# A five-stage graph network on one core: the seams between the stages, and how dst rows are fetched

## The diff under test

- In SAGE0, SAGE1 and GCN GpSimd no longer waits, after its last gather, for the last round to be normalised (or transposed) before the first scatter; each scatter still waits for its own parked round.
- In REL the loads of sums follow the rounds that have landed, as in the other stages; rows can be loaded ahead of the end of the edge stage. GpSimd reports each landed round.
- The `dst` rows are fetched straight into `parked`, with indices straight from `dst_i`, in unrolled code; two copies per round are gone, and a landing is waited for three rounds later instead of one. The last four of the 49 rounds are fetched at the start of ATT's edge stage.
- `rowsg`, the table between SAGE0 and SAGE1, has rows of 128 instead of 132 values; its loads and stores are dense.
- The tables `attsums` and `rows1` are zeroed in 24 steps of double size instead of 49.

```diff
+    LATE = 4
-    rowsg = nc.dram_tensor("rowsg", (N, W), fp32, kind="Internal").ap()
+    rowsg = nc.dram_tensor("rowsg", (N, D), fp32, kind="Internal").ap()
...
-        ZROUND = (PAD + 1) // (ROUNDS * P)
+        ZSTEPS = ROUNDS // 2
+        ZROUND = (PAD + 1) // (ZSTEPS * P)
...
                 elif phase == REL:
                     sp.wait_ge(s_zero_sums, 16 * ZERO_COUNT)
                     sp.wait_ge(s_zero_tables, 16 * ZEROED_TABLES)
-                    for b in range(2):
-                        sp.wait_ge(scattered[b].sem, parity_first(1, b) * 16 * TPR)
-                elif phase == SAGE0:
                     sp.wait_ge(s_due, 1)
...
-                    sp.dma_start(x_data(phase, g) if phase == REL else x_rows(phase, g), ...)
+                    sp.dma_start(x_data(phase, g) if phase in (REL, SAGE1) else x_rows(phase, g), ...)
...
-                    if phase in CHASED:
+                    if phase in SEG_PHASES:
                         gate(sp)
-                        base = rounds_landed.credit + parked_before(phase)
-                        due = sp.value_load(due_i[0:1, CHASED.index(phase), at(g)], min_val=base, max_val=base + ROUNDS)
+                        base = rounds_landed.credit + seg_index(phase) * ROUNDS
+                        due = sp.value_load(due_i[0:1, seg_index(phase), at(g)], min_val=base, max_val=base + ROUNDS)
                         sp.wait_ge(rounds_landed.sem, due)
...
-                                 out_data(phase, g) if phase == GCN else out_rows(phase, g)).then_inc(stored[s].sem, 16)
+                                 out_data(phase, g) if phase in (SAGE0, GCN) else out_rows(phase, g)).then_inc(stored[s].sem, 16)
...
+                def rel_landed(r):
+                    b = r.mod(2)
+                    pool.wait_ge(scattered[b].sem, scattered[b].after(r.div(2), parity_first(seg_index(phase), b)))
+                    pool.sem_inc(rounds_landed.sem, 1)
...
+                def fetch_dst(r):
+                    if phase == REL:
+                        gate(pool)
+                        need = pool.value_load(need_i[0:1, r:r + 1], min_val=1, max_val=GROUPS)
+                        pool.wait_ge(rows_stored.sem, need)
+                        gate(pool)
+                    for j in range(TPR):
+                        t = r * TPR + j
+                        pool.indirect_dma_start(
+                            out=parked[:, t, :], out_offset=None, in_=rows1[:, :],
+                            in_offset=bass.IndirectOffsetOnAxis(ap=dst_i[:, t:t + 1], axis=0),
+                            bounds_check=bound, oob_is_err=False).then_inc(fetched[r % 4].sem, 16)
+
+                def dst_landed(r):
+                    pool.wait_ge(fetched[r % 4].sem, (r // 4 + 1) * 16 * TPR)
+                    pool.sem_inc(dst_parked.sem, 1)
+
+                def late_dst(r):
+                    if r.i is None and r.offset < LATE:
+                        fetch_dst(ROUNDS - LATE + r.offset)
+                    if r.i is None and r.offset < LATE + 3:
+                        dst_landed(ROUNDS - LATE - 3 + r.offset)
...
-                                     (lambda r: gather(r, range(2, 4)), 0), (lambda r: add_pair(r, 1), 4)],
+                                     (lambda r: gather(r, range(2, 4)), 0), (late_dst, 0), (lambda r: add_pair(r, 1), 4)],
                               ROUNDS, GOT, behind=GOT)
                 elif phase == REL:
-                    run_steps(pool, [(gather, 0), (scatter, 3 + extra(phase))], ROUNDS, 2, behind=1)
+                    run_steps(pool, [(gather, 0), (scatter, 3 + extra(phase)), (rel_landed, 5 + extra(phase))], ROUNDS, 2, behind=1)
                 else:
                     run_steps(pool, [(gather, 0)], ROUNDS, GOT, behind=GOT)
-                    if phase == SAGE1:
-                        pool.wait_ge(turned.sem, turned.credit + (seg_index(phase) + 1) * ROUNDS)
-                    else:
-                        pool.wait_ge(h_ready.sem, h_ready.credit + normalised_before(phase) + ROUNDS)
-                    gate(pool)
                     for r in range(ROUNDS + 2):
...
-                def fetch_dst(r):
-                    b = r.mod(2)
-                    nc.gpsimd.tensor_copy(didx[:, b, :], dst_i[:, bass.ds(r.scaled(TPR), TPR)])\
-                        .then_inc(didx_ready.sem, 1)
-                    gate(pool)
-                    need = pool.value_load(need_i[0:1, bass.ds(r.scaled(1), 1)], min_val=1, max_val=GROUPS)
-                    pool.wait_ge(rows_stored.sem, need)
-                    pool.wait_ge(didx_ready.sem, didx_ready.after(r))
-                    pool.wait_ge(dst_parked.sem, dst_parked.before(r, 2))
-                    gate(pool)
-                    for j in range(TPR):
-                        pool.indirect_dma_start(
-                            out=got[:, b, j, :], out_offset=None, in_=rows1[:, :],
-                            in_offset=bass.IndirectOffsetOnAxis(ap=didx[:, b, j:j + 1], axis=0),
-                            bounds_check=bound, oob_is_err=False).then_inc(fetched[b].sem, 16)
-
-                def park_dst(r):
-                    b = r.mod(2)
-                    pool.wait_ge(fetched[b].sem, fetched[b].after(r.div(2)))
-                    gate(pool)
-                    nc.gpsimd.tensor_copy(parked[:, bass.ds(r.scaled(TPR), TPR), :], got[:, b, :, :])\
-                        .then_inc(dst_parked.sem, 1)
...
-                    run_steps(pool, [(fetch_dst, 0), (park_dst, 1)], ROUNDS, 2, behind=2)
+                    nc.gpsimd.memset(parked[:, TILES - 1, :], 0.0).then_inc(s_padded, 1)
+                    pool.wait_ge(s_padded, 1)
+                    for r in range(ROUNDS - LATE):
+                        if r >= 3:
+                            dst_landed(r - 3)
+                        fetch_dst(r)
```

More of the change, by code:

```diff
@@ L228, in gnn_stack_kernel @@
         due_rounds = sb("due_rounds", [P, 1])
-        due_f = sb("due_f", [P, len(CHASED)])
-        due_i = sb("due_i", [1, len(CHASED), P], i32)
+        due_f = sb("due_f", [P, len(SEG_PHASES)])
+        due_i = sb("due_i", [1, len(SEG_PHASES), P], i32)
         zero_at = early(1)
@@ L239, in gnn_stack_kernel @@
         gidx = sb("gidx", [P, GOT, TPR], i32)
-        didx = sb("didx", [P, 2, TPR], i32)
         sidx = sb("sidx", [P, GOT, TPR], i32)
@@ L329, in gnn_stack_kernel @@
         s_gate = sem("s_gate")
+        s_padded = sem("s_padded")
         gidx_ready = Signal(sem("gidx_ready"), 1)
@@ L336, in gnn_stack_kernel @@
         gathered_c = [Signal(sem(f"gathered_c{b}"), 16 * TPR) for b in range(GOT)]
-        fetched = [Signal(sem(f"fetched{b}"), 16 * TPR) for b in range(2)]
-        didx_ready = Signal(sem("didx_ready"), 1)
-        dst_parked = Signal(sem("dst_parked"), 1, 2)
+        fetched = [Signal(sem(f"fetched{b}"), 16 * TPR) for b in range(4)]
+        dst_parked = Signal(sem("dst_parked"), 1)
         rows_stored = Signal(sem("rows_stored"), 1)
@@ L371, in gnn_stack_kernel @@
         a_acc = Signal(sem("a_acc"), 64)
-        credited = [counts_taken, dst_parked, rounds_landed, h_ready, turned, ht_ready, htm_ready, y_ready, eq_ready, msg_ready, seg_done, seg_out,
+        credited = [counts_taken, rounds_landed, h_ready, turned, ht_ready, htm_ready, y_ready, eq_ready, msg_ready, seg_done, seg_out,
                     a_h, a_turned, a_ht, a_qkv, a_q, a_logit, a_exp, a_res, a_sum, a_out, a_eq]
@@ L485, in x_data @@
         def x_data(phase, g):
-            return dense(g.mod(8)) if phase == REL else x_rows(phase, g)[:, :, 0:D]
+            return dense(g.mod(X_SLOTS.get(phase, 8))) if phase in (REL, SAGE1) else x_rows(phase, g)[:, :, 0:D]
         def x_cols(phase, g, c):
@@ L503, in out_data @@
         def out_data(phase, g):
-            return dense(RING - 4 + g.mod(4)) if phase == GCN else out_rows(phase, g)[:, :, 0:D]
+            return dense(RING - 4 + g.mod(4)) if phase in (SAGE0, GCN) else out_rows(phase, g)[:, :, 0:D]
         def x_landed(eng, phase, g):
@@ L545, in gnn_stack_kernel @@
         ZERO_COUNT = ZPARTS + (1 if ZLEFT_A else 0) + (1 if ZLEFT - ZLEFT_A else 0)
-        ZEROED_TABLES = 2 * (ROUNDS + 1)
-        ZROUND = (PAD + 1) // (ROUNDS * P)
-        assert 0 < PAD + 1 - ROUNDS * ZROUND * P <= P
+        ZSTEPS = ROUNDS // 2
+        ZROUND = (PAD + 1) // (ZSTEPS * P)
+        ZTAIL = PAD + 1 - ZSTEPS * ZROUND * P
+        ZEROED_TABLES = 2 * (ZSTEPS + 2)
+        assert ZTAIL // P and ZTAIL % P
         @block.sync
@@ L581, in zero_tables @@
                                  zeros[:, 0:ZROUND * W]).then_inc(s_zero_tables, 16)
-            run_steps(sp, [(zero_tables, 0)], ROUNDS, 1)
+            run_steps(sp, [(zero_tables, 0)], ZSTEPS, 1)
             for table in (attsums, rows1):
-                sp.dma_start(table[ROUNDS * ZROUND * P:PAD + 1, :], zeros[0:PAD + 1 - ROUNDS * ZROUND * P, 0:W])\
+                sp.dma_start(table[ZSTEPS * ZROUND * P:PAD + 1 - ZTAIL % P, :].rearrange("(p r) c -> p (r c)", p=P),
```

(18 more changed lines are left out.)

## The computation

```python
edge_index = jnp.stack([src, dst])
h = jnp.maximum(_layernorm(x, axis=-1), 0.0)
x = x + _L0_gnn_ref(h, ...)   # REL:  relu(segment_sum(h[src] @ W[type], dst) + h @ W_loop + b)
h = jnp.maximum(_layernorm(x, axis=-1), 0.0)
x = x + _L1_gnn_ref(h, ...)   # ATT:  4 heads; q of src rows, k and v of dst rows; summed by src
h = jnp.maximum(_layernorm(x, axis=-1), 0.0)
x = x + _L2_gnn_ref(h, ...)   # SAGE0, SAGE1: x @ W_self + mean(x[src]) @ W_neigh + b, then layer norm
h = jnp.maximum(_layernorm(x, axis=-1), 0.0)
x = x + _L3_gnn_ref(h, ...)   # GCN:  degree-normalised sum of (h @ W)[src], with self loops
```

## Baseline

| | |
|---|---|
| median of 3 runs (lowest to highest) | 4878.1 us (4876.57 to 4878.93) |
| profiled execution, its own time | 4884.65 us |
| its span | 4882.9 us |
| TensorE matmul busy | 2811.4 us (58%) |
| VectorE busy | 2507.4 us (51%) |
| GpSimd busy | 2441.1 us (50%) |
| ScalarE busy | 1948.1 us (40%) |
| moved by DMA | 638.77 MB, mean 131 GB/s |
| mean granted TensorE clock | 0.804 |

### One profiled run, no edit

How to read it: one execution, slowest core, us unless ns; L and a number is a source line. 1 busy time by engine, 2 the same in 40 slices (tenths; PEclk the granted TensorE clock), 3 DMA queues, 4 the chain that set the end, 5 groups by cost and what they waited for, 6 DMA issues and landing times.

```text
span 4882.9 us, 81866 instructions
## 1 busy us (share of the span) xinstructions
PE 2811.4 (58%) x19724; PEld 2458.8 (50%) x19724; DVE 2507.4 (51%) x11513; ACT 1948.1 (40%) x5393; POOL 2441.1 (50%) x2379
## 2 busy tenths in 40 slices
PE   4888888775666530056711575666128857750288
PEld 4788876664555530055610354665017646640277
DVE  5666658884555438823300685232019864430298
ACT  1222227664444421145510684232016645540287
POOL 4565544667888864455477003545750025557400
PEclk9999999997777765579855897887559978875599
DMA  7333327872333339811121694111129951111298
GB/s 287 134 116 115 114 101 232 239 239 61 41 41 41 41 72 315 292 47 39 31 72 61 209 283 136 35 34 46 55 74 327 315 173 38 37 53 59 86 280 262
DMA packets 336602, 638.77 MB, mean 131 GB/s; under 512 B 62000, under 2 KB 90832, under 8 KB 335208
## 3 DMA queue, kind: packets, MB, share of 16 engines
q1 hardware_dynamic: 241758, 502.00, 31.6%
q0 software_dynamic: 90944, 133.85, 12.4%
q10 hardware_dynamic: 3786, 1.65, 0.1%
HBM read 371.35 MB, written 277.50 MB: 133 GB/s over the span
## 4 chain that ended last, share of the span: by engine, by line
PE 18%; another core or an unknown queue 17%; issue 10%; ACT 9%; DVE 4%; SPq 4%; DMA 1%; ACTq 0%; POOL 0%; DVEq 0%; POOLq 0%
PE bank L1210 6%; ACT n_h L1043 5%; PE bank L1206 3%; PE bank L1194 3%; PE bank L1286 2%; PE bank L1176 2%; PE bank L1146 1%; DVE out_stats L1661 1%; SPq L647 1%; ACT e_h L921 1%; DVE out_mv L1668 1%; DMA ring<-sums 1%; ACT out_sd L1082 1%; SPq L630 1%
## 5 line engine op out<-in xcount | busy, mean ns | idle before, releaser
L749 POOL DMA_INDIRECT got<-rows,gidx x588 | 602.4, 1024 | 716.4 <-DMA rows<-ring 354.4
L784 POOL DMA_INDIRECT sums<-parked,last_i x588 | 571.5, 972 | 234.7 <-issue 179.1
L958 ACT ACTIVATE psum_out<-bank 128x132 f32<-128x132 f32 x784 | 219.7, 280 | 938.2 <-PE bank L1210 466.6
L1286 PE MATMUL bank<-ident,n_h 128*128 128x128 f32 x1176 | 202.5, 297 | 656.3 <-ACT n_h L1043 458.5
L1210 PE MATMUL bank<-psum_out,eq 128*128 128x132 f32 x1568 | 388.4, 333 | 230.9 <-issue 125.0
L1043 ACT ACTIVATE n_h<-ring 128x128 f32<-128x128 f32 x1176 | 482.3, 482 | 75.5 <-DVE ring L1717 43.8
L1311 PE MATMUL bank<-ring,ident 128*128 128x128 f32 x2352 | 470.9, 282 | 49.0 <-issue 49.0
L1286 PEld LDWEIGHTS bank<-ident,n_h 128*128 128x128 f32 x1176 | 130.3, 146 | 716.2 <-ACT n_h L1043 507.3
L749 POOL DMA_INDIRECT got<-rowsg,gidx x196 | 195.6, 998 | 469.8 <-DMA rowsg<-ring 293.3
L1057 ACT ACTIVATE n_ht<-bank 128x512 f32<-128x512 f32 x294 | 175.5, 597 | 635.6 <-remote 471.2
L1191 PE MATMUL bank<-parked 128*128 128x128 f32 x3136 | 411.9, 287 | 18.8 <-issue 10.7
(11 more groups left out here) (181 smaller groups left out, 7220.6 us busy)
## 6 DMA issues: line engine op xcount, KB each, us to landing
ring<-sums SPq DMA_DIRECT2D x392, 264.0 KB
ring<-rows SPq DMA_DIRECT2D x392, 264.0 KB, 4.5
rows<-ring SPq DMA_DIRECT2D x294, 264.0 KB
attsums<-parked SPq DMA_DIRECT2D x49, 528.0 KB
rows<-parked SPq DMA_DIRECT2D x49, 528.0 KB
ring<-attsums SPq DMA_DIRECT2D x98, 264.0 KB
rowsg<-ring SPq DMA_DIRECT2D x98, 264.0 KB
ring<-rowsg SPq DMA_DIRECT2D x98, 264.0 KB
```

Of the source, the lines that this page charges most:

```text
L749: pool.indirect_dma_start(out=got[:, b, j, 0:width], out_offset=None, in_=table[:, :], in_offset=bass.IndirectOffsetOnAxis(ap=gidx[:, b, j ...
L784: pool.indirect_dma_start(out=sums[:, :], out_offset=bass.IndirectOffsetOnAxis(ap=last_i[:, t:t + 1], axis=0), in_=parked[:, t, :], in_off ...
L1286: last = nc.tensor.transpose(bank[b][:, k * P:(k + 1) * P], rows, ident[:, :])
```

## Expected

The prediction took GpSimd's queue of indirect DMAs to set the order where the change acts. Gains of 48 (scatters), 10 (REL's seam), 15 (late fetches) and 4 (narrower table) sum to 77 us, so 4801 us, range 4755 to 4860.

## Timing with the edit

Run time went up by 0.64%.

The changed kernel takes 4913.85 us (median of 10 runs, 4897.09 to 4930.45), the kernel before beside it on the same chip 4879.13 us (10 runs). The ratio is 1.0064, with a 95% interval of 1.0047 to 1.0080: 0.64% slower. The profiled execution of the changed kernel took 4923.73 us, its span is 4922.0 us.

What follows compares the result with a forecast made beforehand.

Steps and rivals of the forecast that it cites:

- 48 us net: SAGE0, SAGE1 and GCN: gain from earlier scatters, up to 51.9 us, less 4 us for overlap the first groups lose.
- starting them earlier shifts everything behind them: SAGE0, SAGE1, GCN: the scatters' end releases a node stage, so an earlier start gains up to 51.9 us in sum.
- The rival: Last four edge rounds crawl beside scatters, covered node groups are lost: 4910 us; slower by over 0.2% had chance 0.08.
- 84 us lost in node groups: Three scatter stages: about ten groups a stage, 2.8 us each, no longer done under cover, 84 us lost.
- 25 us in REL's nodes: REL's node stage: the lockstep of GpSimd and the stores may lengthen by 0.5 us per round, 25 us more.
- the vanished copies: REL's node stage: copies partly beside the wait for SyncE's report, counted against the added due-value reads as zero.
- The late fetches: Last four fetch rounds leave the tail ahead of ATT's first gather: about 21 us, counted as 15 us gained.
- ATT's filling hides most: Start of ATT: its filling hides most of the about 21 us of moved fetch rounds, so 15 us is counted.
- REL's seam: Between REL's edge and node stages: rows and sums loaded ahead take away about 10 us of filling.
- The narrower `rowsg`: Table between SAGE0 and SAGE1: saves 3% of one transfer in three or four, about 4 us.

## Looking back

### Why the prediction was wrong

**The main cause.** The prediction had it that the scatters' end releases each node stage, so that starting the scatters 13.7 to 21.7 us earlier moves everything forward, 52 us at most and 48 us net. It missed that step, "starting them earlier shifts everything behind them". With the waits gone the first scatter comes 1.3 us after the last gather, but the last five or six edge rounds are then not yet parked. They crawl while GpSimd issues scatters back to back: the last one is parked 270 to 275 us after the first scatter, where it was 8 to 10 us. The gaps ahead of the scatters shrink by 50.9 us in the three stages, and the scatter stages grow by 82.0 us (from 751.3 to 833.3 us), because the last scatters need the last rounds. GpSimd idles either way: 21.74, 13.66 and 16.47 us ahead of the scatters before, and 20.85, 27.30 and 23.72 us just ahead of the last rounds' scatters now. What follows the last scatter is 17.2 us shorter. With the waits alone taken out of the kernel before, the time ratio was 0.9999 (0.9982 to 1.0015): a forecast gain of 48 us that was not there. With the waits put back into the changed kernel the ratio to the kernel before was 1.0032 (1.0015 to 1.0048), measured on another chip than the 1.0064. So the first part of the change brought nothing. Why the kernel came out slower, and not the same, shows in the 39.1 us between the two traces: gaps, scatter stages and what follows them make 13.9 us; REL and ATT make 16.2 us, since REL's node stage grew by 22.3 us and ATT's edge stage by 23.1 us, for only 29.8 us gained ahead of them; 9.2 us more in the gathers are within what such sums vary by.

**How one reads it.** The view of the longest waits, in 2460 to 2700 us of the changed kernel, has the edge tail's engines waiting for one another (us in total, times, longest):

```profile
ACT psum_out L964 <- remote: 174.8, 9, 33.8
PEld bank L1216 <- issue: 127.1, 6, 33.1
```

ScalarE's copy of a segment sum, 0.28 us long, waits for a matmul. In the timeline of that kernel that matmul (two records) is long done when the copy starts:

```profile
2468.15 0.81 PE L1216 MATMUL bank<-psum_out,eq 128*128 128x132 f32 x2 [11.65 <-ACT psum_out L964]
...
2483.91 0.28 ACT L964 ACTIVATE psum_out<-bank 128x132 f32<-128x132 f32 x1 [15.44 <-issue]
```

It ends by the record at 2468.96 us and the copy starts at 2483.91 us, 15 us later. In the other direction the matmul starts at 2468.15, just behind the copy that it waits for (2467.82 to 2468.10). Node groups in the kernel before wait in the same way in their scatter stage, 2470 to 2690 us:

```profile
DVE n_t L1772 <- remote: 205.9, 6, 35.7
ACT n_ht L1057 <- remote: 202.1, 6, 35.0
```

and with pauses in the scatters the second of these waits, in 2480 to 2700 us, is down to 0.9 us a time:

```profile
ACT n_ht L1054 <- PE bank L1283: 34.6, 38, 1.8
```

The Trainium skill, "SBUF — State Buffer", section "SBUF: two separate sides", says that engine ports and DMA ports are apart, and that a compute operation cannot be slowed by a DMA. This trace agrees as far as single instructions go: the copy takes 0.28 us in the crawl as elsewhere. What grows is the wait between two engines. The Trainium skill's "TensorE: Matmul & The Clock Gate", section "The cost: per-tile semaphore tail", puts an increment at about 26 ns; the 15 us here are, by an estimate from that figure, over 500 increments long, so serialised increments alone do not explain them.

**The rival had the mechanism.** The prediction's strongest way to the other side was that the last four edge rounds crawl beside the scatters, for 4910 us. The crawl is what the traces show, and 4913.85 us was measured. The prediction gave all slower outcomes together a chance of 0.08. The row that should have weighed more was on the table: 13 matmuls in 40 us of scatters. What does that to node groups does it to edge rounds. That the rival's number came so close is luck in part. It had 84 us lost in node groups after the scatters, where the stretches after the last scatter shrank by 17.2 us and the loss showed in the scatter stages. Gaps, scatter stages and what follows them together cost 13.9 us, where the rival had 36; it made up for that by still counting the 15 and 4 us that the fetches and the narrower table did not bring. Its 25 us in REL's nodes were right (22.3 us).

**REL's nodes.** The prediction set the vanished copies against the added read of a due value, as zero. The node stage grew by 22.3 us, from 367.8 to 390.1 us. With the reads taken out from the ninth group on, it took 375.5 us, on a chip where the stage took 372.1 us without reads and with the copies, and 403.4 and 398.4 us with the reads. The fetch rounds stand 7.85 us apart (median) before, 8.41 us in the changed kernel, and 7.85 us without reads and without copies. So the copies had lain beside a wait and cost nothing, and the reads, about 1.2 us each and two to a round, lengthened each round by 0.56 us.

**The late fetches.** Forecast: 15 us gained. The gap ahead of ATT's first gather did shrink by 20.1 us, but ATT grew by 23.1 us. "ATT's filling hides most" is the step that failed. In that stage GpSimd's queue sets the pace: it issues 392 indirect DMAs in 666.0 us and has only 27.1 us of idle stretches over 0.5 us. Sixteen more issues, with the 0.3 us after each, made 21.7 of the 23.1 us. With all fetches back in REL's node stage, ATT took 671.4 us instead of 689.1 us, and gap and stage together 688.1 us instead of 692.6 us.

**What held, and what is unsure.** REL's seam gave 9.7 us up to the first stored rows, forecast 10 us. Traces from one other chip show less of it: 755.4 us up to that point where loads are not made ahead, and 751.1, 751.3 and 755.6 us where they are, so 0 to 4 us. The narrower `rowsg` was to give 4 us; no run isolates it, and in SAGE0's nodes the DMA engines move 280 GB/s at a share of 0.89 where it was 279 GB/s at 0.90, so nothing of it is seen. The gathers of the three stages are 9.2 us longer in the changed kernel's trace, but with the same gather code such sums differ by 8.5 us between two traces of one chip (1062.7 and 1071.2 us), and by 30 us over all traces (1061.7 to 1091.8 us), so I read nothing from this.

**What stays open.** That GpSimd's back-to-back scatters hold up the others is shown by the pauses: with one after every round the kernel before, without its three waits, took 4460.99 us beside 4887.0 us. It is not shown that any unbroken issue of indirect DMAs does this. In ATT's edge stage GpSimd issues gathers and additions with 0.3 us between them for hundreds of microseconds, and the others run on. Here is a stretch of 40 us of the kernel before: after the length, busy us and instructions of matmuls, weight loads, VectorE, ScalarE and GpSimd, then granted clock, DMA share and GB/s:

```profile
1500.00:1540.00 40.00, 24.27 (x148) 22.26 (x147) 20.49 (x83) 18.95 (x56) 32.65 (x25) 0.76 0.34 42
```

That is 148 matmuls beside 25 indirect DMAs, where SAGE0's scatters have 13 matmuls beside 32. The rate (one per 1.6 us against one per 1.28 us), the kind of transfer and the length of the series without a wait differ, and no run separates these. The pauses, too, lower the rate (19 in 40 us) as well as they break the series. Which part of the chip holds the engines up is not shown either. The ends of matmuls are modelled in the profile, so the trace cannot tell a late matmul from a late signal of it.

### What to carry to other kernels

An engine's idle time ahead of a long burst may be what lets the others finish; before it is removed, look at what they do during the burst (matmuls per 40 us), not only at which wait ends last. Where GpSimd issues scatters back to back for hundreds of microseconds and the other engines stand nearly still, try pauses: here about 3.3 us after every four scatters, 489 us in all, made the kernel 426 us faster. In a lockstep of two engines, look at what a new register read on one side adds to a whole turn: here two reads of about 1.2 us added 0.56 us. Work can be hidden in another stage only if the engine that does it has idle time there.

### What the runs showed of the hardware

- Beside back-to-back scatters (one per 1.28 us) the other engines are nearly stopped, 10 matmuls in 40 us, though the DMA engines are only busy at a share of 0.13 and move 42 GB/s. With a pause after every fourth scatter they move 199 GB/s in the same place at a share of 0.64. So the amount of the scatters' traffic was not the limit.
- The time from a matmul's recorded end to the start of the copy that needs it was 15 us in the example, and ScalarE's longest idle stretch ahead of such a copy was 33.8 us. The hop from ScalarE to TensorE beside it stayed under 0.1 us.
- GpSimd's issue without a pause is not enough for the effect: beside 25 gathers and additions in 40 us, with GpSimd busy for 32.65 us of them, the other engines do 148 matmuls.
- The dose is not linear: 12 pauses in a stage of 49 rounds gave 0.67%, 48 gave 8.7%.
- The granted clock in the stretch of scatters with 10 matmuls in 40 us is 0.50, the lower level of 1.2 GHz. With pauses the mean over the kernel rises from 0.801 to 0.829, so a part of the gain may come from it; this was not separated.
